# Two 16-head attentions of a fused decoder: VectorE's block transposes in place of TensorE's around the division, and three of four head groups' exponentials read straight from the PSUM banks

**Profile.** The page is one execution under the profiler, slowest core; times in us unless marked ns, Lnnn a source line. Parts: engine busy times, 40 slices in busy tenths (PEclk is TensorE's granted clock), DMA queues, the critical chain, the costliest instruction groups (busy, mean ns, idle before and its releaser), DMA issues.

```text
span 927.1 us, 20122 instructions
## 1 busy us (share of the span) xinstructions
PE 851.1 (92%) x5868; PEld 609.7 (66%) x5869; DVE 561.4 (61%) x1640; ACT 438.7 (47%) x1159; POOL 458.6 (49%) x609
## 2 busy tenths in 40 slices
PE   5989689997988999998999988998899999999995
PEld 2666479875877888887777765555455555555553
DVE  3799638849126989888887898583233333333325
ACT  2556345445526777777777864211232323223224
POOL 3999512103135454633455444777744545454545
PEclk9999989998999999999999999999899999999998
DMA  8610111000039999981511100756445555555547
GB/s 300 197 67 6 34 30 36 24 18 12 24 89 308 290 314 326 277 238 41 201 36 37 36 30 32 273 206 213 103 83 92 84 88 88 85 92 83 94 60 253
DMA packets 86642, 113.50 MB, mean 122 GB/s; under 512 B 8224, under 2 KB 77600, under 8 KB 86048
## 3 DMA queue, kind: packets, MB, share of 16 engines
q1 hardware_dynamic: 71392, 90.49, 32.1%
q0 software_dynamic: 14448, 19.34, 12.9%
q10 hardware_dynamic: 720, 2.63, 0.8%
HBM read 48.40 MB, written 64.05 MB: 121 GB/s over the span
## 4 chain that ended last, share of the span: by engine, by line
PE 71%; DVE 7%; POOL 7%; issue 6%; ACT 4%; DMA 4%; SPq 0%; POOLq 0%; DVEq 0%; ACTq 0%
PE bank L1046 46%; PE bank L1059 7%; PE bank L1522 6%; PE bank L1495 3%; PE bank L1532 3%; POOL arena L896 2%; POOL arena L877 1%; DMA ys<-arena 1%; DMA const<-in_const 1%; DVE arena L2436 1%; POOL arena L872 1%; PE bank L1390 1%; PE bank L1232 1%; PE bank L1038 1%; DMA arena<-ys 1%
## 5 line engine op out<-in xcount | busy, mean ns | idle before, releaser
L1046 PE MATMUL bank<-arena 128*128 (+6 forms) x1344 | 423.1, 455 | 16.8 <-ACT arena L1683 8.9
L1046 PEld LDWEIGHTS bank<-arena 128*128 128x128 f32 (+1 forms) x1344 | 230.3, 191 | 131.1 <-issue 96.2
L1006 POOL DMA_INDIRECT ys<-arena x79 | 123.2, 1559 | 117.3 <-DVE arena L2552 103.0
L2542 DVE SCALAR_TENSOR_TENSOR arena<-arena,bank 128x256 f32<-128x256 f32 x79 | 38.0, 481 | 143.8 <-ACT arena L1929 143.8
L1929 ACT ACTIVATE arena<-bank 128x256 f32<-128x256 f32 x79 | 30.4, 385 | 176.0 <-PE bank L1046 176.0
L1059 PEld LDWEIGHTS bank<-const,arena 128*128 128x128 f32 x572 | 69.7, 142 | 66.3 <-issue 56.8
L855 POOL TENSOR_TENSOR lr<-mv,const 128x1 f32<-128x1 f32 x48 | 9.2, 192 | 187.9 <-DVE mv L1978 187.8
L2436 DVE TENSOR_REDUCE arena<-bank 128x4 f32<-128x512 f32 x128 | 87.0, 680 | 23.7 <-PE bank L1495 12.1
L1059 PE MATMUL bank<-const,arena 128*128 128x128 f32 x572 | 94.2, 277 | 6.6 <-DMA arena<-grid 2.6
L1889 ACT ACTIVATE arena<-arena 128x512 f32<-128x512 f32 x116 | 74.1, 638 | 38.0 <-DVE arena L2442 37.1
L1522 PE MATMUL bank<-const,arena 128*128 128x128 f32 x512 | 79.7, 278 | 4.3 <-ACT arena L1896 3.4
(11 more groups left out here) (288 smaller groups left out, 1339.1 us busy)
## 6 DMA issues: line engine op xcount, KB each, us to landing
grid<-arena SPq DMA_DIRECT2D x1, 37264.0 KB, 132.0
arena<-in_f_w SPq DMA_DIRECT2D x18, 768.0 KB, 7.2
arena<-grid SPq DMA_DIRECT2D x79, 137.0 KB, 2.7
arena<-ys SPq DMA_DIRECT2D x8, 512.0 KB, 8.0
inT<-in_ctxT SPq DMA_DIRECT2D x30, 128.0 KB, 2.0
X<-in_x SPq DMA_DIRECT2D x1, 2048.0 KB, 15.6
arena<-in_c_w SPq DMA_DIRECT2D x2, 1024.0 KB, 5.0
ys<-arena SPq DMA_DIRECT2D x1, 2048.0 KB, 10.3
```

What stands on the lines that cost most here:

```text
L1006: pool.indirect_dma_start(ys, bass.IndirectOffsetOnAxis(ap=number, axis=0), s_y[t.ring(YR)], None, compute_op=ALU.add).then_inc(l_sy[t.rin ...
L1046: m = pe.matmul(o, lhs[k], rhs[k], start=k == 0, stop=k == n - 1)
L2542: dve.scalar_tensor_tensor(out=f_a[0][:, t.p * EF:(t.p + 1) * EF], in0=f_h[t.p], scalar=s_w[t.p], in1=bank[2 + t.p][:, EF:2 * EF], op0=ALU ...
```

**Timings so far.**

| | us |
|---|---|
| median of 3 timed executions | 927.88 (925.97 to 929.93) |
| profiled execution: span from its first to its last instruction | 927.1 |
| PE busy | 851.1 (92%) |
| DVE busy | 561.4 (61%) |
| ACT busy | 438.7 (47%) |
| POOL busy | 458.6 (49%) |

**Task.**

```python
# L1_attn (self attention), 16 heads of width 16
qkv = x @ w_qkv + b_qkv
scores = einsum('bqhd,bkhd->bhqk', q, k) * 16 ** -0.5
attn = softmax(scores)
out = einsum('bhqk,bkhd->bqhd', attn, v).reshape(B, N, C) @ w_proj + b_proj
# L1_xattn (cross attention on the context), the same with a causal mask
scores = where(tril, einsum('bhqd,bhkd->bhqk', q, k) / sqrt(16), -inf)
y = einsum('bhqk,bhkd->bhqd', softmax(scores), v) ... @ Wo.T + bo
```

**Change tried.** The turning is done by DVE. Its `transpose` turns each 32 x 32 block of a tile by itself. As every head fills one strip of 32 partitions, block transposes of bank 0 give, for strip i and 32 queries, a block with queries on the partitions; the division is done there on `d_o`, and a second block transpose brings the quotients back with channels on the partitions. The channels then lie in another order than before, which the rows of both output weights follow (`strip_rows`, prepared on the host). Gone are `d_oTc_` and `d_atc_` on ACT and `d_back_` and `d_atp_` on PE. `DIRECT` is 3 and `direct` no longer asks for the turn: in all 32 turns the groups 0 to 2 take the exponential from the bank and only group 3 is subtracted. All scores are made with the opposite sign (the scale and the mask), so that DVE's minimum is already the bias, ACT's exponential has scale -1 and the negation is gone.

```diff
-DIRECT = 2
+DIRECT = 3
-        def direct(n, b, r):
-            return n == 1 and HB < b < HB + 7 and r < DIRECT
+        def direct(r):
+            return r < DIRECT
 # PE
-                    if direct(n, t.b - 1, 0):
+                    if n == 1 or t.b:
                         wait(pe, d_exp.again(n), t, DIRECT, back=1)
                 def d_pv_(t, n=n):
-                    wait(pe, d_atc.again(n), t, 1, back=1)
+                    wait(pe, d_bk.again(n), t, 1, back=1)
-                def d_back_(t, n=n):
-                    wait(pe, d_oTc.again(n), t, 1)
-                    transposes(bank[0], lambda k: d_oT[t.p][:, k, :], NQ, P).then_inc(d_bk.sem, 1)
-                def d_atp_(t, n=n):
-                    wait(pe, d_div.again(n), t, 2)
-                    transposes(bank[0], lambda k: d_at[t.p][:, k * P:(k + 1) * P], KC, P).then_inc(d_atp.sem, 1)
 # ACT
-                        if direct(n, t.b, r):
+                        if direct(r):
                             wait(act, d_pTp.again(n), t, NQ, back=2)
                             for i in range(QH):
                                 at = QH * r + i
                                 m = act.activation(d_S[t.p][:, at, :], bank[3 + r][:, i * P:(i + 1) * P], ACT.Exp,
-                                                   bias=d_mx[t.p][:, at:at + 1])
+                                                   bias=d_mx[t.p][:, at:at + 1], scale=-1.0)
-                        act.activation(v, v, ACT.Exp).then_inc(d_exp.sem, 1)
+                        act.activation(v, v, ACT.Exp, scale=-1.0).then_inc(d_exp.sem, 1)
-                def d_oTc_(t, n=n):
-                    act.copy(d_oT[t.p], bank[0][:].rearrange("p (g q) -> p g q", g=NQ)).then_inc(d_oTc.sem, 1)
-                def d_atc_(t, n=n):
-                    act.copy(d_atT[t.p], bank[0][:, 0:D].rearrange("p (k t) -> p k t", k=KC)).then_inc(d_atc.sem, 1)
 # DVE
-                        dve.tensor_reduce(mx, s_, AX.X, ALU.max).then_inc(dm.sem, 1)
+                        if direct(r):
+                            if n == 1 or t.b >= 2:
+                                wait(dve, d_exp.again(n), t, r + 1, back=2)
+                            dve.tensor_reduce(mx, s_, AX.X, ALU.min).then_inc(dm.sem, 2)
+                            return
+                        dve.tensor_reduce(mx, s_, AX.X, ALU.min).then_inc(dm.sem, 1)
                 def d_div_(t, n=n):
+                    wait(dve, d_pv.again(n), t, 1)
+                    dve.transpose(d_o[t.p].rearrange("p h d -> p (h d)"), bank[0][:]).then_inc(d_bk.sem, 1)
                     wait(dve, d_bk.again(n), t, 1)
-                    wait(dve, d_atp.again(n), t, 1, back=2)
-                    o = bank[0][:].rearrange("p (h d) -> p h d", h=H)
-                    dve.reciprocal(d_rs[t.p], o[:, :, HD]).then_inc(d_div.sem, 1)
+                    dve.reciprocal(d_rs[t.p], d_o[t.p][:, :, HD]).then_inc(d_div.sem, 1)
                     wait(dve, d_div.again(n), t, 1)
-                    dve.tensor_tensor(d_at[t.p].rearrange("p (h d) -> p h d", h=H), o[:, :, 0:HD],
+                    dve.tensor_tensor(d_at[t.p].rearrange("p (h d) -> p h d", h=H), d_o[t.p][:, :, 0:HD],
                                       d_rs[t.p].unsqueeze(2).to_broadcast([P, H, HD]), ALU.mult)\
                        .then_inc(d_div.sem, 1)
+                    wait(dve, d_div.again(n), t, 2)
+                    wait(dve, d_op.again(n), t, 1, back=2)
+                    dve.transpose(d_atT[t.p].rearrange("p k (q t) -> p (k q) t", t=2 * HD),
+                                  d_at[t.p].rearrange("p (s k d) -> p k s d", s=2, d=HD)).then_inc(d_atc.sem, 1)
 # host
+def strip_rows():
+    k, i, r, d = np.meshgrid(np.arange(KC), np.arange(QH), np.arange(2), np.arange(HD), indexing="ij")
+    return ((QH * (KC * r + k) + i) * HD + d).reshape(-1)
```

More of the change, by code:

```diff
@@ L114, in constants @@
     c[:, CONST["causal"]] = np.where(j <= p, 0.0, NEG)
-    strips = [np.where(j[:, RS * i:] <= RS * i + p % RS, 0.0, NEG) for i in range(NQ)]
+    strips = [np.where(j[:, RS * i:] <= RS * i + p % RS, 0.0, -NEG) for i in range(NQ)]
     c[:, CONST["strips"]] = halves(np.concatenate(strips, axis=1))
@@ L461, in build @@
         d_kx = [A(KC, 2, P) for _ in range(2)]
-        d_oT = [A(NQ, P) for _ in range(2)]
+        d_o = [A(H, 2 * HD) for _ in range(2)]
         d_pT = [A(H, P) for _ in range(2)]
@@ L646, in build @@
         d_div = step("d_div", 2, tiles=TILES)
-        d_atp = step("d_atp", 1)
         d_atc = step("d_atc", 1)
@@ L1560, in _ @@
                 last = lambda stage: None if n == 0 else stage
-                rounds.append([(d_pT_(0), 5), (d_proj_, 3), (d_back_, 6), (last(h_fill_(1)), 6), (d_pT_(1), 5),
-                               (d_scores_, 4), (d_atp_, 6), (c_scatter_ if n == 0 else None, 0), (e_late_ if n == 0 else None, 0),
+                rounds.append([(d_pT_(0), 5), (d_proj_, 3), (last(h_fill_(1)), 6), (d_pT_(1), 5),
+                               (d_scores_, 4), (c_scatter_ if n == 0 else None, 0), (e_late_ if n == 0 else None, 0),
                                (last(h_fill_(2, 3)), 7), (last(f_turn_), 7), (d_pT_(2), 5), (d_v_ if n == 0 else None, 3),
@@ L1873, in d_qkc_ @@
                     for k in range(KC):
-                        act.activation(d_qT[t.p][:, k, :], bank[1][:, k * P:(k + 1) * P], ACT.Identity, scale=SCALE,
+                        act.activation(d_qT[t.p][:, k, :], bank[1][:, k * P:(k + 1) * P], ACT.Identity, scale=-SCALE,
                                        bias=d_bq[:, k:k + 1]).then_inc(qk.sem, 1)
@@ L1912, in _ @@
                 last = lambda stage: None if n == 0 else stage
-                rounds.append([(d_oTc_, 6), (last(h_fill_(0)), 6), (d_pTc_(0), 5), (d_exp_(3), 5), (d_qkc_, 3),
-                               (d_pTc_(1), 5), (d_atc_, 6), (last(h_fill_(1)), 6), (last(h_fill_(2, 3)), 7),
+                rounds.append([(last(h_fill_(0)), 6), (d_pTc_(0), 5), (d_exp_(3), 5), (d_qkc_, 3),
+                               (d_pTc_(1), 5), (last(h_fill_(1)), 6), (last(h_fill_(2, 3)), 7),
                                (last(f_copy_), 7), (d_pTc_(2), 5), (d_exp_(0), 4),
@@ L2433, in stage @@
                         mx = d_mx[t.p][:, QH * r:QH * (r + 1)]
-                        if direct(n, t.b - 2, 0):
-                            wait(dve, d_exp.again(n), t, DIRECT, back=2)
-                        dve.tensor_reduce(mx, s_, AX.X, ALU.max).then_inc(dm.sem, 1)
+                        if direct(r):
[4 more added lines that the diff above has]
+                        dve.tensor_reduce(mx, s_, AX.X, ALU.min).then_inc(dm.sem, 1)
                         wait(dve, dm, t, 2 * r + 1)
-                        if direct(n, t.b, r):
-                            dve.tensor_scalar(mx, mx, -1.0, None, ALU.mult).then_inc(dm.sem, 1)
-                            return
                         wait(dve, d_pTp.again(n), t, NQ, back=2)
```

12 lines of the change are left out of this document (4 added, 8 removed).

**Forecast.** PE was taken to bound D, a PE-ACT ring E, and DVE the routing turns. Gains of 7.2, 2.0, 1.0, 4.9, 0.8 and 1.5 summed to 17.4 us: span 909.7, median 910.5 us, range 902 to 924.

**After the run.** Change in run time: -1.4%.

The changed kernel takes 915.85 us (914.3 to 916.88), the one before, run beside it, 928.61 (925.97 to 929.93): a ratio of 0.986, 95% interval 0.9842 to 0.9879. The span of the profiled execution falls from 927.1 to 914.4 us, by 12.7, where 17.4 were forecast. The direction and the range hold; the gain is 4.7 us smaller than its sum.

The account below looks back on a forecast made before the run.

Parts of the forecast that it names:

- The sum: Whole kernel: all forecast gains together, 17.4 us, taking the span from 927.1 to 909.7 us.
- the ring over bank 7: E: PE's transposes and ACT's exponentials and copies take turns on bank 7, limiting a turn to 7.86 us.
- the stretch behind: The part after the attentions: starts earlier by the same gain and keeps its length.
- D, 7.2 forecast: Ten turns of D: each goes from 9.06 to 8.34 us, together 7.2 us.
- PE's 0.72 us a turn: D: removing `d_back_` and `d_atp_` takes 0.44 + 0.28 = 0.72 us from a full PE in each turn.
- It fits, with 0.14 to spare: D: DVE's 8.2 us a turn fits beside PE's 8.34, the forecast's thinnest margin.
- the 8.2 us: D: DVE's turn after the change, 7.59 us of work plus about 0.6 us waiting for `d_out_`.
- E, 4.9 forecast: Twelve turns of E: each gains 0.41 us, going from 8.27 to 7.86, together 4.9 us.
- rival 2: E: direct groups cost 1.18 us in a row of three, E gains nothing, 916 us; chance 0.14.
- Rival 1: E: PE is the limit there too, gaining another 3.7 us, 906.8 us; chance 0.14.
- Routing and the end, 2.3 forecast: Three routing turns gain 0.6 us; from the last scores to the first scatter 1.7 us.
- Filling and changing over, 3.0 forecast: Pipeline filling ahead of D gains about 1.0 us; four turns changing over gain 0.5 each, 2.0 us.

Follow-up runs that it names:

- Experiment 7: The kernel of experiment 6 with D's scatter product moved on PE from behind the scores to behind `d_pT_(2)`: 911.08 us, ratio 0.9826.
- experiment 6: Changed kernel with the biases of q and k left out in D, two ACT instructions of 256 columns replacing four of 128: 911.53 us, ratio 0.9811.
- experiment 5: Changed kernel with two more 128 x 256 block transposes on DVE in every turn, into a tile nobody reads: 918.48 us, ratio 0.9884.
- experiment 9: Changed kernel with the reciprocals written to bank 0, so the multiplication has one input in PSUM: 915.46 us, ratio 0.9845.
- Experiment 4: Changed kernel with one bias for the four heads in groups 0 to 2, one 512-column exponential replacing four: 910.72 us, ratio 0.9816.
- experiment 3: Changed kernel with exponential 2 moved behind `d_pTc_(0)` in ACT's list in E: 918.09 us, ratio 0.9903.
- experiment 8: Changed kernel with one bias for the four heads in all four groups, no subtraction left on DVE: 905.4 us, ratio 0.9742.

**Why the prediction was right, and where its sizes were off.**

**The sum.** The forecast's mechanism is the one that ran: PE limits D, the ring over bank 7 limits E up to its eleventh turn, DVE limits the routing turns, and the stretch behind keeps its length to 0.3 us. The sum was 17.4 and the span gave 12.7; the difference lies in these terms. (The start that the forecast gave for the first scatter, near 557, doesn't fit its own sum, by which it is 555.9; measured 560.35.)

**D, 7.2 forecast, 6.0 measured.** "PE's 0.72 us a turn" was 0.61. Distances between starts gave the transposes' own cost rightly, but not what their going does to neighbours: the scatter product moved up behind the scores and became 0.10 longer. Experiment 7 shows it, and gives the 0.14 back; that PE waited there for ACT's bias instructions is excluded by experiment 6. Why this pair of products is slow was not tried.

**DVE's margin in D.** "It fits, with 0.14 to spare" was wrong as a statement, though the conclusion held. Of the 8.2 us, 0.6 were a wait for PE. A wait that another engine ends is room too: experiment 5 added 0.66 us of transposes without lengthening D, and 0.20 of the wait was left. So the margin was at least 0.66.

**E, 4.9 forecast, 2.9 measured.** The forecast took one ring of 7.86 for all twelve turns. The ring sets the pace in the seven turns in the middle, and there it is 8.03 long; that costs 1.2 of the missing 2.0. The mechanism was right, the links mis-sized: `d_pTc_(0)` queued right behind the exponentials takes 0.71 (taken 0.59, from a row of before where such a copy came behind a short one); 1.96 from `d_pT_(1)` to the next `f_turn_` (taken 1.93); and 1.39 up to exponential 0 (1.37). The first three turns, without `f_turn_`, gained more than forecast, 0.49 each (+0.2). The eleventh gained 0.19 (-0.2). The step that failed is the twelfth turn: it was taken to gain 0.41 like the others and lost 0.41 (-0.8). DVE's routing limits it already; 0.2 of it is the multiplication (experiment 9: 8.48), and an addition of 128 x 128 (L2243) took 0.63 in place of 0.22. It started 0.17 us behind a POOL instruction that reads X, where before the change it started ahead of it; that this is the cause was not tried. The exponentials themselves are as taken: 469.48 less 468.47 is 1.01. The Trainium skill, "ScalarE: Activation LUTs", section "What ACT_TABLE_LOAD costs", would give 1.18 for the four instructions as an estimate; the trace doesn't agree with it, and rival 2, which lived on this price, falls. Rival 1 falls too: PE idles 0.22 us ahead of `d_pT_(1)` (0.3 forecast), released by ACT's copy. Experiment 4 bears the ring out by shortening it, and experiment 3 shows only that the stage chosen for moving has another deadline.

**Routing and the end, 2.3 forecast, 1.6 measured.** The step that failed is that the multiplication keeps its price when its inputs move to SBUF. It costs 0.2 more where POOL's copy meets it, in each turn where DVE is full, and 0.45 more once behind the last scores (0.88 us). Experiment 9 shows it: with one input in PSUM the three routing turns between scores gain 0.79 on the kernel before (0.6 forecast) and the stretch from the last scores to the first scatter 1.78 (1.7 forecast). The Trainium skill has this rule, in "SBUF — State Buffer", section "Who interferes with whom": a DVE instruction with two SBUF inputs contends with a GpSimd instruction that reads SBUF. The trace agrees (0.62 against 0.42 us, and 0.60 against 0.40 on POOL); it should have been weighed before.

**Filling and changing over, 3.0 forecast, 2.4 measured.** They had been estimated roughly, as about half of a turn's saving, and came near. No experiment takes them apart, so this may be luck.

**What to carry to other kernels.**

Where engines take turns on one buffer, add up the ring: each link's latency in the order in which the lists put it, also where every engine's mean load is under the limit. Two edits that each lose (+1.2% and +0.3%) can gain together (-1.4%), when one makes the room that the other needs, so test the parts before judging the whole. And count an engine's wait for another as room, not as work; before moving a stage, look for who else waits for it.

**What the runs showed of the hardware that was not expected.**

- A 128 x 256 fp32 multiplication on DVE with both inputs in SBUF took 0.43 us alone and 0.61 to 0.62 when it met POOL's copies that read SBUF (thirteen turns of E). Beside POOL's additions and multiplications it took anything from 0.43 to 0.88. It depended on when: started 0.75 us behind POOL's scaling of X (1.23 us long) it took 0.43, started 0.17 us behind it (experiment 8) 0.65. With one input in PSUM it took 0.42 in all 32 turns, whatever POOL did.
- A 128 x 128 fp32 addition of a constant on DVE, SBUF to SBUF, took 0.22 us before and 0.63 after, where it started 0.17 us behind a POOL instruction reading SBUF. It took 0.63 in experiment 9 too, with POOL 0.19 us ahead.
- A product of 120 rows right behind the 32-row matmuls of the scores took 0.54 us to the next start, elsewhere 0.44.
- A 128 x 512 copy from PSUM on ACT took 0.66 to 0.71 us behind the third group of exponentials with a bias column, 0.60 to 0.61 behind the first group, and 0.59 after idle time. Why was not tried.
